# Hyperbolic layer: seven split chunks with a buffer for each half, the first two blocks interleaved, score rows made behind the last aggregation

### Which function is being tuned?

```python
# x: 4096 x 128, adj: 4096 x 4096, float32
x = layernorm(x + gru_layer(x, adj))
# hyperbolic layer
h     = h_add(exp0(log0(x) @ embed), embed_bias)
neigh = exp0(adj @ log0(h))                       # the aggregation
out   = h_add(exp0(log0(concat(x, neigh)) @ layer), layer_bias)
x = layernorm(x + out)
# attention: needs s for all 4096 rows before its first row
s = (x @ H_v)[:, 0]
logits = where(adj != 0, adj * s[None, :], -1e9)
x = layernorm(x + where(adj != 0, softmax(logits), 0) @ x)
x = layernorm(x + three_rounds_of_two_MLPs(x, adj))
# exp0(v) = tanh(|v|) v/|v|,  log0(y) = artanh(min(|y|, 1-1e-6)) y/|y|
```

### What does the change do?

Only chunk 0 stays whole in blocks 2 to 7; chunks 1 to 7 are split, with fourteen half-chunk buffers (four of them over `xT`). Blocks 0 and 1 are both whole, and PE takes six chunks of block 1 ahead of the last chunk of block 0. The per-row work of block 0 moves into block 2, where that of block 1 lies too; from block 3 on, ACT and DVE do their parts for a block at later chunks than before. A semaphore of its own tells ACT that the norms are summed, a table load is written ahead of a wait, and all eight score rows are made behind the last aggregation, in three PSUM banks.

```diff
-HALF_QT, HI_BUFS, GRU_HI_BUFS = QT // 2, 10, 5
+HALF_QT, HI_BUFS, GRU_HI_BUFS = QT // 2, 14, 5
-WHOLE_CHUNKS = {GRU: (0, 1, 7), HYPER: (0, 1, 7)}
+WHOLE_CHUNKS = {GRU: (0, 1, 7), HYPER: (0,)}
...
+        adj_hi += [over(f"adj_hi{10 + i}", xT_at + i * half_bytes, HALF_QT, BW) for i in range(4)]
+        extra_chunk = xT[:, N // 2:].rearrange("p (q w) -> p q w", q=QT)
...
@@ tensor: hyper_out
-                    mm(e[1][:, q:q + 1], sqT[:, q * P:(q + 1) * P], ones[:, 0:1])
-                for q in range(QT):
-                    at = QT + 2 * q
-                    mm(e[1][:, at:at + 2], aggT[:, q * P:(q + 1) * P], side_w[:, SIDES:])
+                    last = mm(e[1][:, q:q + 1], sqT[:, q * P:(q + 1) * P], ones[:, 0:1])
+                last.then_inc(near_summed, 1)
+                for q in range(QT):
+                    mm(e[2][:, 2 * q:2 * q + 2], aggT[:, q * P:(q + 1) * P], side_w[:, SIDES:])
...
@@ tensor: run_slots
-                if p == HYPER and c == 4 and (not isinstance(b, int) or b > 1):
-                    hyper_score(b - 2)
...
+            def first_hyper_blocks():
+                last = CHUNKS - 1
+                for c in range(last):
+                    pe.wait_ge(nodes_ready, GRU * BLOCKS + c + 1)
+                    aggregate_chunk(HYPER, lifted, 0, 0, c)
+                for c in range(last - 1):
+                    aggregate_chunk(HYPER, lifted, 1, 1, c, slots=False)
+                pe.wait_ge(nodes_ready, GRU * BLOCKS + last + 1)
+                aggregate_chunk(HYPER, lifted, 0, 0, last, slots=False)
+                aggregate_chunk(HYPER, lifted, 1, 1, last - 1, slots=False)
+                hyper_out(0)
+                aggregate_chunk(HYPER, lifted, 1, 1, last, at=extra_chunk, slots=False)
...
@@ tensor: before the attention
-                    hyper_score(BLOCKS - 2)
-                    hyper_score(BLOCKS - 1)
+                    for b in range(BLOCKS):
+                        hyper_score(b)
...
@@ scalar
             def hyper_near(b):
-                act.wait_ge(mm_done, mm_before(HYPER, b) + 1)
+                act.wait_ge(near_summed, b + 1)
...
             def hyper_squares(b):
+                act.preload_act_table_set(SQRT_SET)
                 act.wait_ge(y_made, b + 1)
...
             def hyper(b, c):
                 if c == 5 and in_pass(b - 1):
                     hyper_copy(b - 1)
-                if c == 5 and in_pass(b - 2):
+                if c == 6 and in_pass(b - 2):
                     hyper_var(b - 2)
-                if c == 5 and in_pass(b - 1):
+                if c == 6 and in_pass(b - 1):
                     hyper_near(b - 1)
                     hyper_squares(b - 1)
-                if c == 6 and in_pass(b - 1):
+                if c == 7 and in_pass(b - 1):
                     hyper_log(b - 1)
                     hyper_angle(b - 1)
-                if c == 6 and in_pass(b - 2):
-                    hyper_row(b - 2)
+
+            def second_hyper(c):
+                if c == 3:
+                    hyper_copy(0)
+                    hyper_near(0)
+                    hyper_squares(0)
+                if c == 4:
+                    hyper_log(0)
+                    hyper_angle(0)
+                hyper(2, c)
+
+            def hyper_tail():
+                last = BLOCKS - 1
+                hyper_copy(last)
+                hyper_var(last - 1)
+                hyper_near(last)
+                for b in range(2):
+                    hyper_row(b)
+                hyper_squares(last)
+                for b in range(2, 4):
+                    hyper_row(b)
+                hyper_log(last)
+                hyper_row(4)
+                hyper_angle(last)
+                for b in range(5, last):
+                    hyper_row(b)
+                for k in range(2):
+                    zeros_masked(0, k)
+                hyper_var(last)
+                hyper_row(last)
...
-            round_hi(HYPER, 1, lambda c: hyper(1, c))
-            with act.Fori(2, BLOCKS) as b:
+            round_hi(HYPER, 2, second_hyper)
+            with act.Fori(3, BLOCKS) as b:
                 round_hi(HYPER, b, lambda c: hyper(b, c))
...
@@ vector
             def hyper(b, c):
-                if c == 5 and in_pass(b - 2):
+                if c == 6 and in_pass(b - 2):
                     hyper_end(b - 2)
-                if c == 5 and in_pass(b - 1):
+                if c == 6 and in_pass(b - 1):
                     hyper_layer(b - 1)
-                if c == 6 and in_pass(b - 1):
                     hyper_angle(b - 1)
                 if c == 7 and in_pass(b - 1):
                     hyper_sum(b - 1)
+
+            def hyper_value(c):
+                used = {CHUNKS - 2: 2 * CHUNKS - 1, CHUNKS - 1: 2 * CHUNKS}.get(c, CHUNKS + c)
+                dve.wait_ge(adj_used, HYPER * BLOCKS * CHUNKS + used)
+                dve.wait_ge(value_hi_ready, split_chunks(HYPER).index(c) + 1)
+                tt(at(hyper_lo, c), at(lifted, c), at(hyper_hi, c).bitcast(FP32),
+                   ALU.subtract).then_inc(value_lo_ready, 1)
+
+            def second_hyper(c):
+                if c == 3:
+                    hyper_layer(0)
+                    hyper_value(CHUNKS - 1)
+                if c == 4:
+                    hyper_angle(0)
+                if c == 5:
+                    hyper_sum(0)
+                hyper(2, c)
...
+            for c in split_chunks(HYPER)[:-1]:
+                hyper_value(c)
             steps.restart()
-            subtract_hi(HYPER, 1, lambda c: hyper(1, c))
-            subtract_hi(HYPER, 2, lambda c: hyper(2, c))
+            subtract_hi(HYPER, 2, second_hyper)
             with dve.Fori(3, BLOCKS) as b:
                 steps.restart()
                 subtract_hi(HYPER, b, lambda c: hyper(b, c))
```

More of the change, by code:

```diff
@@ L55 @@
 HALVES = 2 * CHUNKS
-HALF_QT, HI_BUFS, GRU_HI_BUFS = QT // 2, 10, 5
+HALF_QT, HI_BUFS, GRU_HI_BUFS = QT // 2, 14, 5
 MLP_HI_BUFS = 8
-WHOLE_CHUNKS = {GRU: (0, 1, 7), HYPER: (0, 1, 7)}
+WHOLE_CHUNKS = {GRU: (0, 1, 7), HYPER: (0,)}
 SIDES = 4
+SQRT_SET = "sqrt_and_others"
+SCORE_BANKS = 3
 TAIL_ASK, TAIL_SQRT, TAIL_END = 1, 2, 2
@@ L127, in split_count @@
     if p > GRU:
-        before += BLOCKS * len(of(GRU)) - len(of(HYPER))
+        before += BLOCKS * len(of(GRU)) - 2 * len(of(HYPER))
     if p > HYPER:
@@ L193, in build @@
         x_sq = sb("x_sq", TILES)
-        score = sb("score", QT)
+        score = sb("score", TILES)
         side_w = sb("side_w", SIDES + 2)
@@ L235, in build, with score_bank @@
         e = [epi[:, i, :] for i in range(6)]
+        def score_bank(b):
+            return e[3 + b % SCORE_BANKS]
         bank_pair = [epi[:, 2 * i:2 * i + 2, :].rearrange("p h w -> p (h w)")
@@ L254, in build @@
         clip_ready, logs_ready = sem("clip_ready"), sem("logs_ready")
+        near_summed = sem("near_summed")
         near_rooted, near_ready = sem("near_rooted"), sem("near_ready")
@@ L320, in _, with load_hyper @@
             sp.dma_start(xT[:, :], x_feats).then_inc(feats_loaded, 16)
+            def load_hyper(b):
+                for c in range(CHUNKS):
+                    load(b + HYPER * BLOCKS, b, c)
             for p in range(PASSES - 1):
+                if p == HYPER:
+                    load_hyper(0)
+                    for c in range(CHUNKS - 1):
+                        load(1 + HYPER * BLOCKS, 1, c)
+                    sp.wait_ge(adj_loaded[CHUNKS - 1], HYPER * BLOCKS * 16 + 16)
+                    sp.wait_ge(dve_part, BLOCKS)
+                    sp.dma_start(extra_chunk, adj[1, CHUNKS - 1]).then_inc(adj_loaded[CHUNKS - 1], 16)
+                    with sp.Fori(2, BLOCKS) as b:
+                        load_hyper(b)
+                    continue
                 with sp.Fori(0 if p else 1, BLOCKS) as b:
@@ L420, in hyper_score @@
                 pe.wait_ge(score_made, b + 1)
+                if b >= SCORE_BANKS:
+                    pe.wait_ge(score_ready, b - SCORE_BANKS + 1)
                 for q in range(QT):
-                    last = mm(e[2][:, q * P:(q + 1) * P],
-                              score[:, q:q + 1].to_broadcast([P, P]),
+                    column = score[:, b * QT + q:b * QT + q + 1]
+                    last = mm(score_bank(b)[:, q * P:(q + 1) * P], column.to_broadcast([P, P]),
                               ident[:, :])
@@ L466, in run_slots, with aggregate_chunk @@
                     run_slot(p - 1, BLOCKS - 1, c)
-                if p == HYPER and c == 4 and (not isinstance(b, int) or b > 1):
-                    hyper_score(b - 2)
-            def aggregate_chunk(p, value, b, bank, c):
+            def aggregate_chunk(p, value, b, bank, c, at=None, slots=True):
                 pe.wait_ge(adj_loaded[c], (b + p * BLOCKS) * 16 + 16)
@@ L474, in aggregate_chunk @@
                     j = c * QT + q
-                    last = mm(acc[:, bank, :], value[:, j, :], ring[:, c, q, :],
+                    tile = ring[:, c, q, :] if at is None else at[:, q, :]
```

(43 more changed lines are left out.)

### Where does the old version spend its time?

One profiled execution on the slowest core, in us unless ns is written; L12 is line 12 of the kernel. 1 busy time (PEld: TensorE's weight loads), 2 busy tenths in 40 slices (PEclk: granted clock), 3 DMA queues, 4 the chain that ended last, 5 costly groups with the idle time before them and its releaser, 6 DMA issues.

```text
span 1967.2 us, 28596 instructions
## 1 busy us (share of the span) xinstructions
PE 1857.9 (94%) x9320; PEld 1470.4 (75%) x9320; DVE 1631.7 (83%) x2630; ACT 1365.3 (69%) x1637; POOL 0.8 (0%) x7
## 2 busy tenths in 40 slices
PE   7999998899949989899899999999999999999997
PEld 3666564577739989799788888888888888888885
DVE  1675664888879999999698888888888888889997
ACT  1665664777658879798677777777777777776774
POOL 0000000000000000000000000000000000000000
PEclk9999999999969999999999999999999999999998
DMA  9765565688815555455599999999999999999992
GB/s 394 277 254 214 213 238 204 227 322 305 303 68 172 172 173 185 159 190 177 212 342 343 342 341 342 342 341 343 344 342 342 343 343 342 342 345 347 354 353 102
DMA packets 75820, 545.68 MB, mean 277 GB/s; under 512 B 8544, under 2 KB 8544, under 8 KB 9824
## 3 DMA queue, kind: packets, MB, share of 16 engines
q1 hardware_dynamic: 75744, 544.58, 75.8%
HBM read 542.45 MB, written 2.10 MB: 277 GB/s over the span
## 4 chain that ended last, share of the span: by engine, by line
PE 70%; DVE 21%; issue 4%; ACT 3%; DMA 1%; DVEq 1%; SPq 0%; ACTq 0%
PE acc L358 59%; PE epi L358 11%; DVE ring L916 7%; DVE ring L1226 7%; DVE adj_lo L916 2%; DVE t L922 1%; DMA ring<-in_adj 1%; ACT t L661 0%; ACT adj_hi L821 0%; DVE stats L936 0%; DVE work L919 0%; DVE stats L1063 0%; DVE lifted L919 0%; ACT t L643 0%; DVE sc L916 0%
## 5 line engine op out<-in xcount | busy, mean ns | idle before, releaser
L916 DVE TENSOR_TENSOR adj_lo<-ring,adj_hi 128x1024 fp32r<-128x1024 f32 x780 | 902.9, 1220 | 154.0 <-ACT adj_hi L821 150.1
L821 ACT ACTIVATE adj_hi<-ring 128x1024 fp32r<-128x1024 f32 x780 | 771.6, 1050 | 104.5 <-PE acc L358 93.7
L358 PE MATMUL acc<-adj_hi,value_hi 128*128 128x512 f32 x1280 | 533.8, 417 | 6.3 <-DVE adj_lo L916 6.3
L358 PE MATMUL acc<-adj_hi,value_lo 128*128 128x512 f32 x1280 | 500.5, 391 | 0.0
L358 PE MATMUL acc<-adj_lo,value_hi 128*128 128x512 f32 x1280 | 499.3, 390 | 0.0
L358 PEld LDWEIGHTS acc<-adj_hi,value_hi 128*128 128x128 f32 x1280 | 240.5, 188 | 73.1 <-DVE adj_lo L916 15.0
L358 PEld LDWEIGHTS acc<-adj_lo,value_hi 128*128 128x128 f32 x1280 | 240.5, 188 | 66.2 <-issue 18.7
L358 PEld LDWEIGHTS acc<-adj_hi,value_lo 128*128 128x128 f32 x1280 | 240.2, 188 | 51.2
L539 PE MATMUL epi<-ident,ring 128*128 128x128 f32 x1024 | 137.6, 283 | 21.7 <-ACT ring L765 13.3
L765 ACT ACTIVATE ring<-ring,minus_max 128x2048 f32<-128x2048 f32 x64 | 128.4, 2006 | 30.5 <-DVE minus_max L919 30.1
L358 PE MATMUL acc<-x_gru,work 128*128 128x128 f32 x1024 | 130.4, 282 | 17.2 <-ACT work L785 17.1
(11 more groups left out here) (175 smaller groups left out, 1881.1 us busy)
## 6 DMA issues: line engine op xcount, KB each, us to landing
ring<-in_adj SPq DMA_DIRECT2D x448, 1024.0 KB, 4.8
ring<-in_adj_rows SPq DMA_DIRECT2D x64, 1024.0 KB, 5.2
xT<-in_x_feats SPq DMA_DIRECT2D x1, 2048.0 KB, 26.7
out<-x_gru SPq DMA_DIRECT2D x8, 256.0 KB, 5.3
x_in<-in_x_nodes SPq DMA_DIRECT2D x1, 1792.0 KB, 9.0
w<-in_weights SPq DMA_DIRECT2D x1, 1024.0 KB, 13.0
brow<-in_rows SPq DMA_DIRECT2D x1, 320.0 KB, 14.2
x_in<-in_x_nodes SPq DMA_DIRECT2D x1, 256.0 KB, 3.1
```

What stands on the lines that cost most here:

```text
L358: return nc.tensor.matmul(o, lhsT, rhs, start=start, stop=stop)
L821: nc.scalar.activation(adj_hi[hi_buffer(p, c, h)][:, :, :], ring[:, c, part, :], ACT.Copy).then_inc(hi_ready, 1)
L916: return v.tensor_tensor(o, a, b, op)
```

### How fast was the old version?

| what | us |
| --- | --- |
| time, median of 3 runs (lowest to highest) | 1967.63 (1965.98 to 1967.91) |
| the profiled execution's own time | 1969.02 |
| its span in the profile | 1967.2 |
| PE / DVE / ACT busy over the span | 1857.9 / 1631.7 / 1365.3 |
| chain that ended last: PE / DVE / ACT | 70% / 21% / 3% |
| rounding of one half chunk on ACT, mean | 1.05 |
| subtraction of one half chunk on DVE, mean | 1.22 |

### What did the forecast say?

DVE was taken as the limit: six blocks of 28.5 us, plus 12.3, less 7, plus 1.4, end at today's 547; waits of 14 to 21 us and a 2.5 us tail saving net about +15, so 1982 us, range 1965 to 1997.

### What happened to the run time?

Slower: a run takes 1.6% more time than it did.

| | before | after |
| --- | --- | --- |
| time, median, us (lowest to highest of 4) | 1966.81 (1965.56 to 1967.91) | 1997.67 (1996.69 to 1999.64) |
| ratio after / before, 95% interval | | 1.0158 [1.0141, 1.0176] |
| the profiled execution, us; its span | 1969.02; 1967.2 | 1996.69; 1994.9 |
| end of the last aggregation in the pass | 547.04 | 574.23 |
| start of the attention | 570.33 | 599.67 |

The kernel became 30.9 us slower (27.7 between the two profiled executions). Of the 27.7 us, 27.2 stand at the end of the last hyperbolic aggregation, 2.1 more are lost in the tail behind it, and the later passes give 1.6 back.

What follows compares the result with a forecast made beforehand.

Steps and rivals of the forecast that it cites:

- the tail: Behind the last aggregation: about 2.5 us saved by one table load less and an earlier norm, rows mostly hidden in ACT's waits.
- DVE's time per block: Steady hyperbolic blocks: fourteen subtractions and row work make 28.5 us on DVE, plus an estimated 2 to 3 us idle.
- DVE's subtractions: Steady blocks: fourteen in place of ten, 1.16 us each, lift DVE from 23.9 to 28.5 us and make it the limit.
- The bound of PE: Steady blocks: two more split chunks and no score turn leave PE 25.2 us per block, against 27.56 before.
- the rival that PE paces the block at 25.2 us: If ACT's lead hides waits and row work overlaps better: 20 us faster, about 1946 us; faster by over 0.2% given 0.14.
- The idle time ahead of subtractions: DVE in three blocks before the change: 11.1 us idle there, left out of the 23.9 us counted as occupied per block.
- The mechanism of the waits: DVE reaches the angle step while ACT still has squares, chunk 7's rounding and a table load: 2 to 3 us per block.
- The hole in the start: PE's gap at 341 to 349.5 us: interleaving fills it, so DVE can begin block 2 near 369 us.

### Why the prediction missed in size

Slower was forecast, by 14 us (1982, with a range up to 1997); it became slower by 30.9, just outside the range. The engine that sets the pace was named rightly; two terms of the sum were wrong, DVE's time per block and the tail.

**The main cause was the one named: DVE's subtractions.** Splitting two more chunks takes 1.5 us per block from PE and gives DVE four more subtractions of 1.15 us. DVE had 27.56 us per block and was occupied for about 24 of them, so it became the engine that sets the pace. A run confirms it directly: with only these four subtractions cut to a sliver, and the rounding, the matmuls and the order of the row work left as changed, the kernel took 1972.5 us instead of 1997.7, and a block 28.9 instead of 33.0 us. With five chunks split again and the new order kept it took 1970.0. The opposite explanation, that the new order of the row work alone makes the loss, gave back 5.2 us when the order alone was undone (1992.4), and taking away PE's waits for ACT's copies gave back nothing (1999.7).

**The bound of PE and the rival that PE paces the block at 25.2 us.** Where five chunks were split, the blocks took 26.5 to 26.8 us against the 26.7 that the same prices give for three whole and five split chunks, so the prices held. The 25.2 us with seven split chunks were never put to the test: PE was busy 27.5 to 30.2 us per block there, at a granted clock of 0.84 to 0.95, and stood waiting for the rest. PE did not set the pace in any run with seven split chunks.

**The step that failed first: DVE's block, put at 28.5 us of work and 2 to 3 of waits, measured 33.0.** The work is 16.1 for subtractions and 12.6 for rows, 28.7 and near the forecast. The idle time ahead of subtractions was put at nothing, as slack that would vanish; 1.0 us of it stands in each block, mostly behind DVE's own small operations. And the waits for ACT are 3.3 us (2.5 for the logs, 0.8 for the root). The mechanism of the waits was the one forecast: ACT does the squares, then the rounding of chunk 7, then a table load, and only then the logs. The chain that ended last shows it in block 2 of the kernel after (start us, length us, what), and DVE waits for the logs the same 2.5 us in each of the later blocks:

```profile
399.53 0.69 ACT t L766 x4
400.36 1.99 ACT adj_hi L901 x2
402.37 1.28 ACT L778
403.66 0.30 ACT logs L778
403.96 0.20 ACT logs L779
404.18 0.18 DVE sc L992
```

About 2 us per block over the middle of the forecast, in blocks 3 to 7, are 10 of the 16 us missed. Putting the row work back at its earlier places, with seven chunks split, did not remove the waits: 2.5 us per block for ACT's rounding came in their place, because ACT, which runs in order, stood 7.9 us per block at an operation that waits for DVE.

**The step that failed second: the tail, forecast 2.5 us shorter, is 2.1 us longer** (599.67 - 574.23 = 25.4 against 570.33 - 547.04 = 23.3). The forecast counted on one table load less and an earlier norm, with the score rows hidden in ACT's waits. But ACT's program now has seven score rows and two masks between its links, where one row stood before. ACT's timeline in the tail of the kernel after:

```profile
577.99 0.20 ACT L749 ACTIVATE var_out<-var_in 128x4 f32<-128x4 f32 x1 [1.38 <-DVE var_in L995]
...
580.65 0.60 ACT L791 ACTIVATE xT<-epi 128x512 f32<-128x512 f32 x1 [0.87 <-PE epi L383]
581.76 0.60 ACT L791 ACTIVATE xT<-epi 128x512 f32<-128x512 f32 x1 [0.52 <-PE epi L383]
582.37 1.28 ACT L762 ACT_TABLE_LOAD   x1
583.67 0.31 ACT L766 ACTIVATE t<-t 128x128 f32<-128x128 f32 x1
```

Two rows that PE has first to turn stand ahead of the table load, and the squares start at 583.67 although DVE had made their input by 581.68: 9.4 us behind the end of the aggregation, where they stood 7.7 behind it before (554.76 - 547.04, by the line `554.76 0.57 ACT t L717 x3` of that kernel's chain of waits). That the rows hide in ACT's waits was wrong for these two. The 1.38 us that ACT waits for block 6's variance are not the cause. With five chunks split and the row work at its earlier places that wait is gone, and the squares still come 9.4 us behind the end of the aggregation (554.39 - 544.95), right behind the second row:

```profile
552.48 0.60 ACT L791 ACTIVATE xT<-epi 128x512 f32<-128x512 f32 x1 [1.11 <-PE epi L383]
553.10 1.28 ACT L762 ACT_TABLE_LOAD   x1
554.39 0.31 ACT L766 ACTIVATE t<-t 128x128 f32<-128x128 f32 x1
```

The tail takes 25.4 us in that kernel too, and the same in every other kernel that was run with the eight rows behind the last aggregation but one, where it takes 27.0. The 4.6 us between -2.5 and +2.1 are the second part of the miss. No run put the rows back alone, so that the rows make the tail longer rests on the traces.

**The hole in the start was filled as forecast, and its gain did not last.** PE ran on at 341 us and DVE began block 2 at 368.7 (forecast 369); block 2 started 7.5 us earlier than before. But block 2 carries the row work of two blocks and starts with DVE idle until chunk 6 of block 1 has been read: it took 39.6 us. With the seven split chunks and the order undone and the interleaved start kept, block 2 still took 37.9 us and the kernel 1967.7, the time of the kernel before. With ACT's copies moved ahead as well, block 2 took 33.2 us and the kernel 1965.0 (0.9981 of before, interval 0.9969 to 0.9992). So a kernel with the interleaved start can come out ahead, but little of the 7.5 us is left, and no run separates the start from the score turn that was taken out of the blocks.

**What remains:** the two profiled executions differ by 27.7 us, the medians by 30.9, as the one before lies 2.2 us above its median and the one after 1.0 below; the passes behind this one give 1.6 us back in the profile (1395.2 us from the start of the attention on, against 1396.9). In the profiles of the other runs that stretch takes 1394.2 to 1397.0 us, so the 1.6 lie within its scatter.

A page's rule bears on the main cause. By "VectorE: DVE Perf Modes" of the Trainium skill (section on the errata of SBUF sources), a float32 tensor_tensor add of N elements takes (N + 151) / 0.96 ns, an estimate of 1224 ns for the 1024 of a half chunk; the trace agrees, with 1218 to 1220 for these subtractions. The tier table of that page of the Trainium skill lists float32 tensor_tensor at its slowest mode only. By that table these subtractions can be taken away from DVE, as the runs did, but not made faster by a mode; no run here tried another form.

### What carries over to other kernels?

Work that is moved off a saturated engine lands somewhere: before splitting more chunks, add up each receiving engine's occupied time per block, its own small gaps included, and compare it with the new period; here DVE stood 3.2 us per block for ACT's rounding (9.7 in three blocks), which is slack, and was given 4.6. Once an engine paces a loop, its waits for the others add to the period (3.3 us per block here), and moving one of them in an in-order program tends to move the wait (from the logs to the rounding, from the copies to the subtractions). A gain at the start of a pipeline counts only if the block behind it can take it up, so look at what the first blocks after the start must carry.

### What did the runs show of the hardware?

PE's granted clock fell around a wait, and PE's work behind it ran at the lower of the two levels (1.2 in place of 2.4 GHz). In the kernel after, PE had stood 2.75 us and then did the narrow matmuls of the row work; the next matmuls of 512 columns start 0.43 us apart, and those a few us later 0.22 (timeline of PE):

```profile
448.54 1.87 PE L383 MATMUL epi<-ones,sqT 128*128 128x1 f32 x8 [2.75 <-ACT sqT L743]
...
454.26 0.63 PE L383 MATMUL acc<-adj_lo,hyper_hi 128*128 128x512 f32 x1
454.69 0.63 PE L383 MATMUL acc<-adj_hi,hyper_lo 128*128 128x512 f32 x1
...
458.80 0.39 PE L383 MATMUL acc<-adj_lo,hyper_hi 128*128 128x512 f32 x1
459.02 0.39 PE L383 MATMUL acc<-adj_hi,hyper_lo 128*128 128x512 f32 x1
```

The granted clock was 0.50 of full speed in the slow stretch and 0.99 a little later (windows; the clock is the third figure from the end):

```profile
453.69:457.67 3.98, 3.98 (x11) 3.12 (x11) 3.98 (x5) 1.09 (x1) 0.00 (x0) 0.50 0.00 0
458.00:463.00 5.00, 5.00 (x23) 4.05 (x23) 4.68 (x12) 0.00 (x0) 0.00 (x0) 0.99 0.60 206
```

No cost of it is seen in these blocks: DVE, which paced them, waited there for ACT and behind its own operations and not for PE. A run with ACT's copies moved ahead does not settle it: the block stayed at 33.0 us, but PE then stood for DVE, and its granted clock was 0.90 to 0.95 there as well.

A table load on ACT cost its own 1.28 us and no more: the logs start at 403.66, 0.01 us after the load that began at 402.37. "ScalarE: Activation LUTs" of the Trainium skill (What ACT_TABLE_LOAD costs) gives the same 1283 ns and adds a drain of about 1380 ns to every switch; this trace does not show that drain, and here the measurement decides.
